# Two transformer blocks on eight cores: the inverse of layer 0's row sums by logarithm and exponential instead of a reciprocal

## The chip, the cores and the metric

The kernel runs on the eight cores of one Trainium2 chip. Every core computes its own part and no core sends anything to another. The metric is the device time in microseconds of the slowest core, and the time of a version is the median of its runs.

## The reference

Four batches of 1024 tokens of width 128 pass two blocks, each an attention and a feed-forward part with a residual and a layer norm behind each. Cut to what matters:

```
x = norm(x + attn0(x))   # 8 heads of 128, 2 key/value heads, keys and values of rank 32, causal softmax
x = norm(x + ffn0(x))    # one 128x128 product of int8-quantised rows and columns
x = norm(x + attn1(x))   # 16 heads of 8, rotary embedding, causal softmax
x = norm(x + ffn1(x))    # ternary weights 128 -> 512 -> 128, exact gelu
```

The change touches attn0 alone. There `probs = softmax(scores)` and `y = probs @ v`. The kernel computes exp(scores - row maximum), multiplies these by v and by ones, and divides the one product by the other. This division is what is changed.

## The kernel before

**Tiles and stages.** Two cores share a batch. Both compute layer 0 for all 1024 tokens; of layer 1 each computes four of the eight row tiles of 128 (slots 0 to 3). Work is cut into 12 groups: groups 0 to 7 are layer 0 (pair of row tiles c = 0 to 3, key/value head g = 0 or 1), groups 8 to 11 are layer 1 (one slot each).

A group runs like this. `max`: PE computes scores (L796) into one of three banks `ps_s`, and DVE takes the row maximum (L1235 with a causal mask, L1238 without) and frees the bank. `split` and `X`: the maxima are negated, transposed and moved by DMA into extra rows of the queries. `exp`: PE computes transposed scores with the maximum subtracted (L812) into one of two banks `ps_st`, and ACT takes the exponential (L847). POOL masks the diagonal tiles (L952). `values`: PE multiplies the probabilities by V and, in layer 0, by a block of ones (L759), so that the accumulator `ps_acc` holds 256 columns of values and 256 columns of sums. `take`: ACT copies the accumulator to `OT` (L854), which has two buffers.

In layer 0 `scale` follows on DVE: a reciprocal of the sums (L1171) and a multiply into `aT0` (L1172). When both groups of a pair are scaled, `Y` on PE multiplies `aT0` by `wvo` (L694), where `wvo` is the product of the values' up-projection and the output projection, copied out of PSUM by DVE. The chain of the pair goes on: residual and statistics (L1105, L1042, L1045), reciprocal root on POOL (L976, L977), norm1 with quantisation, QX, FF, norm2, XT, KS and QS (rotary products), POOL's sums and head masks (own, rot, heads_hi, heads), DMAs that build layer 1's keys and queries (`move QS`), and from there the maxima of layer 1. The tail is layer 1's output projection and its MLP with gelu on ACT, for which ACT changes its table and changes back. For small products with a name (the rounds: Y, X, FF, SUM and so on) there are two banks `ps_pt`.

**What sets the order.** Every engine has one queue in order. A planner, `engine_orders()`, writes all five queues before the kernel is built: it runs a list of steps over assumed costs (`COST`), and where several steps are ready on an engine it takes the one with the greatest weight plus `BONUS` (by the step's name) plus `EARLY` (by name and number). `KEEP_WARM` adds bf16 matmuls of 512 columns (L776) ahead of named rounds; their result is overwritten. Their counts add up to 40.

Of the kernel before, what the change touches and what calls it, by code (L numbers as in the profile page):

```python
# [145 lines left out]
def mlp_slots(first):  # L146
# [26 lines left out]
    "own": (('pool', 1000),), "rot": (('pool', 855),), "hi": (('act', 462),), "lo": (('dve', 645),), "heads": (('pool', 600),),  # L173
    "heads_hi": (('pool', 1250),), "gelu": (('act', 1350),), "exp_back": (('act', 2025),), "split": (('dve', 480),),
    "norm1": (('dve', 2304),), "norm2": (('dve', 260),), "norm3": (('dve', 260), ('pool', 420)), "norm4": (('dve', 286),),
    "rhs": (('dve', 2040),), "abs": (('act', 960),), "ternary": (('pool', 1875),),
# [242 lines left out]
def two_blocks(nc, xT_d, xr_d, packA_d, packB_d, rope_d, b2_d, qrows_d, krows_d, out_d):  # L419
    ctx = ExitStack()  # L420
    with ctx:
# [895 lines left out]
```

## Time and profile before

| what | us |
|---|---|
| median of three runs | 243.65 (243.45 to 244.92) |
| the profiled execution's own time | 245.17 |
| its span, core 2, the slowest | 243.5 |
| spans of the eight cores | 237.3 to 243.5 |

The profile is of one execution on the slowest core. The span runs from the first to the last instruction; the execution's own time is 1.67 us longer. PE is TensorE's matmul, PEld its weight load, DVE VectorE, ACT ScalarE, POOL GpSimd, SP the DMA queue. In the timeline a row is: start in us, duration in us, engine, line, operation, output and inputs, count, and in brackets the idle time before it with what ended it. DVE and PE rows whose releaser is another instruction of DVE mean that PE waited for a place or a result in DVE's queue. "issue" is time for which the profile shows no releaser.

### The profile page before, as it was taken

The page shows a single profiled execution, that of the slowest core. Times are in us where ns is not written, and L with a number is a line of the kernel's source. Part 1 is how long each engine was busy: PE and PEld are TensorE (multiplying, and loading weights), DVE is VectorE, ACT ScalarE, POOL GpSimd, SP SyncE. Part 2 cuts the span into 40 slices and gives each one's busy share as a digit, 9 for nine tenths or more (in the row PEclk, how much of TensorE's full clock was granted, in tenths as well). Part 3 has the DMA queues.
Part 4 walks back from the last instruction along what each step waited for, and adds up shares of the span by engine and source line. Part 5 has one row for each costly group of instructions (what it writes and reads, how often), then busy time and mean ns, then how long its engine had stood idle before and what let it go on. Part 6 is the DMA issues. An engine that isn't in the chain of part 4 may idle for free.

```text
span 243.5 us, 5682 instructions; the slowest of 8 cores (237.3 to 243.5 us)
## 1 busy us (share of the span) xinstructions
PE 219.0 (90%) x1985; PEld 135.7 (56%) x1992; DVE 180.0 (74%) x563; ACT 122.4 (50%) x238; POOL 76.4 (31%) x130
## 2 busy tenths in 40 slices
PE   6887897989779998979999897999989999999783
PEld 3454465655348554655575455657646656554652
DVE  1299999689998899989989858898828887310441
ACT  2224535316334544435556344475565777768731
POOL 7200202948511651406061322325631111120331
PEclk9799999599997999999999998899999999999999
DMA  6930085220000001230223022100022200000000
GB/s 156 288 31 3 4 261 149 57 66 1 5 1 0 14 2 50 57 77 17 53 71 79 19 72 70 43 4 0 3 67 59 74 5 2 3 3 0 13 22 11
DMA packets 9931, 11.64 MB, mean 48 GB/s; under 512 B 2466, under 2 KB 7458, under 8 KB 9762
## 3 DMA queue, kind: packets, MB, share of 16 engines
q1 hardware_dynamic: 9808, 11.06, 18.0%
q0 software_dynamic: 96, 0.23, 0.7%
q8 instruction: 16, 0.26, 0.4%
q14 instruction: 11, 0.09, 0.1%
HBM read 4.59 MB, written 0.26 MB: 20 GB/s over the span
## 4 chain that ended last, share of the span: by engine, by line
PE 64%; DVE 20%; issue 9%; ACT 3%; DMA 2%; POOL 0%; POOLq 0%; SPq 0%; DVEq 0%; ACTq 0%
PE ps_st L812 15%; PE ps_s L796 15%; PE ps_acc L759 10%; PE ps_acc L752 8%; DVE scratch L1235 5%; DVE OT L1171 4%; PE ps_pt L694 2%; DMA xT<-xT_in 2%; DVE mx L1238 2%; PE ps_pt L776 2%; PE ps_pt L713 2%; PE ps_pt L709 2%; PE ps_pt L735 1%; PE ps_pt L662 1%; PE ps_pt L740 1%
## 5 line engine op out<-in xcount | busy, mean ns | idle before, releaser
L847 ACT ACTIVATE probs<-ps_st 128x512 f32<-128x512 f32 x152 | 84.5, 596 | 57.5 <-PE ps_st L812 56.9
L1235 DVE CUSTOM_DVE_ANT_0 scratch<-ps_s,causal 128x256 bf16<-128x256 f32 (+3 forms) x128 | 63.5, 517 | 7.3 <-PE ps_s L796 6.1
L1238 DVE TENSOR_REDUCE mx<-ps_s 128x1 f32<-128x512 f32 x64 | 43.9, 685 | 10.9 <-PE ps_s L796 10.5
L952 POOL TENSOR_SCALAR_AFFINE_SELECT probs<-probs 128x512 f32<-128x512 f32 (+1 forms) x40 | 21.7, 544 | 92.5 <-ACT probs L847 92.2
L796 PE MATMUL ps_s<-KT,queries 96*128 96x512 f32 (+2 forms) x96 | 34.7, 424 | 4.3 <-DVE mx L1238 2.2
L812 PE MATMUL ps_st<-queries,KF 102*128 102x512 f32 x80 | 33.2, 450 | 1.7 <-ACT probs L847 1.7
L796 PE MATMUL ps_s<-KF,queries 100*128 100x512 f32 (+1 forms) x96 | 33.2, 401 | 1.1 <-DVE mx L1235 1.0
L812 PE MATMUL ps_st<-queries,KT 98*128 98x512 f32 x72 | 27.4, 430 | 0.8 <-DMA queries<-mrow 0.6
L796 PEld LDWEIGHTS ps_s<-KT,queries 96*128 96x128 f32 x96 | 17.9, 200 | 15.9 <-DVE mx L1238 5.9
L752 PE MATMUL ps_acc<-probs,V 128*9 128x128 f32 x640 | 24.4, 275 | 0.0
L796 PEld LDWEIGHTS ps_s<-KF,queries 100*128 100x128 f32 x96 | 16.9, 193 | 11.0 <-issue 4.6
L759 PE MATMUL ps_acc<-probs,V 128*32 128x256 f32 (+1 forms) x320 | 22.8, 377 | 0.0
L759 PE MATMUL ps_acc<-probs,ones 128*32 128x256 f32 (+1 forms) x320 | 22.1, 368 | 0.0
L812 PEld LDWEIGHTS ps_st<-queries,KF 102*128 102x128 f32 x80 | 14.7, 194 | 9.9 <-ACT probs L847 6.8
L752 PEld LDWEIGHTS ps_acc<-probs,V 128*9 128x9 f32 x640 | 13.9, 90 | 10.2 <-issue 8.4
L976 POOL TENSOR_SCALAR var<-mv 128x2 f32<-128x2 f32 (+1 forms) x16 | 4.0, 250 | 44.2 <-DVE mv L1045 44.0
L812 PEld LDWEIGHTS ps_st<-queries,KT 98*128 98x128 f32 x72 | 13.8, 201 | 4.9 <-ACT probs L847 2.3
L854 ACT ACTIVATE OT<-ps_acc 128x512 f32<-128x512 f32 x12 | 7.2, 598 | 18.0 <-PE ps_acc L759 15.8
L1171 DVE RECIPROCAL OT<-OT 128x256 f32<-128x256 f32 x8 | 14.0, 1746 | 0.0
L759 PEld LDWEIGHTS ps_acc<-probs,ones 128*32 128x32 f32 x320 | 10.5, 113 | 5.8 <-issue 0.5
L759 PEld LDWEIGHTS ps_acc<-probs,V 128*32 128x32 f32 x320 | 7.4, 111 | 10.1 <-issue 7.8
L977 POOL TENSOR_TENSOR rstd<-var,minus_half 128x2 f32<-128x2 f32 (+1 forms) x16 | 10.2, 639 | 1.3
(144 smaller groups left out, 281.1 us busy)
## 6 DMA issues: line engine op xcount, KB each, us to landing
queries<-QHLm SPq DMA_DIRECT2D x48, 64.0 KB, 2.0
queries<-QHL SPq DMA_DIRECT2D x24, 64.0 KB, 2.5
KF<-QHL SPq DMA_DIRECT2D x48, 32.0 KB, 1.8
rope<-rope_in SPq DMA_DIRECT2D x1, 1024.0 KB, 7.3
packB<-packB_in SPq DMA_DIRECT2D x1, 965.0 KB, 9.4
xT<-xT_in SPq DMA_DIRECT2D x2, 256.0 KB, 6.0
xr<-xr_in SPq DMA_DIRECT2D x1, 512.0 KB, 13.0
packB<-packB_in SPq DMA_DIRECT2D x1, 512.0 KB, 4.2
```

Of the source, the lines that this page charges most:

```text
L694: last = pe.matmul(pt[:, col(t)], aT0[:, arg % 2, g, t, :], wvo[:, g, :], start=(g == 0), stop=(g == KV0 - 1))
L752: last = pe.matmul(acc[BLOCK * j:BLOCK * j + HD1 + 1, P * u:P * u + P], V1[:, i, HU * u + j, :], pr[:, P * j:P * j + P], start=(u == 0 and ...
L759: last = pe.matmul(acc[BLOCK * j:BLOCK * j + LAT, at + n0:at + n0 + n], w, pr[:, n * k:n * k + n], start=(u is not None and i == 0 and at ...
L796: pe.matmul(ps_s[m % S_RING][:, 0:wide], q, k, start=True, stop=True).then_inc(s_full, 1)
L812: pe.matmul(out[:, :], k, q, start=True, stop=True).then_inc(st_full, 1)
L847: act.activation(probs[:, e % PROBS_RING, :], ps_st[e % ST_RING][:, :], ACT.Exp, scale=SCALE[GROUPS[E_STEPS[e][0]][0]]).then_inc(st_free, 1)
L854: act.activation(OT[:, G % 2, :], ps_acc[G % ACC_RING][:, :], ACT.Copy).then_inc(acc_free, 1)
L952: return pool.affine_select(out=view, in_=view, compare_op=ALU.is_ge, fill=0.0, base=0, pattern=[[0, heads], [1, P]], channel_multiplier=-1)
L977: pool.tensor_tensor(rstd[:, k, 0:tiles], var[:, k, 0:tiles], minus_half[:, 0:tiles], ALU.pow).then_inc(rstd_ready, 1)
L1171: then(dve.reciprocal(sums, sums))
L1235: dve.tensor_tensor_reduce(out=scratch[:, m % 2, 0:w], in0=src, in1=(causal0, causal1)[l][:, 512 - w:512], scale=1.0, scalar=LOWEST, op0=A ...
L1238: dve.reduce_max(dst, src, axis=AX.X).then_inc(s_free, 1)
```

## The change

The reciprocal of the row sums s of a group (128x256) becomes: y = exp(-ln(s)) by two activations on ACT, with a new tile `inverse`; then two multiplies on POOL, s*y and o*y (o is the value half of `OT`), in place; then one scalar_tensor_tensor on DVE, (s*y - 2) * (o*y). This is -o*y*(2 - s*y), a Newton step with the sign turned, and `wvo` is negated where it is copied out of PSUM. The step `scale` has three stages now (ACT, POOL, DVE) in place of one, handed on by three semaphores.

ACT's tables are loaded by hand: one with logarithm and exponential at the start, gelu's and back at the places where the tables changed before. So there are four loads as before.

With it go new numbers in the planner's tables: costs (`scale`, `XT`, `V1`, `Z`, `own`, `abs`, `WVO`), bonuses (`scale` +3000, `take` +20000, `Q` +20000, `hi` +63000, `norm3` -40000 and smaller ones), nine new `EARLY` entries, and the warming matmuls: KS 3 loses its one, X 0, QX 2, XT 1 and QX 0 get 1, 2, 1 and 3, 46 in all.

The first piece is on DVE, the second on ACT, the third on POOL, the fourth the copy of WVO on DVE, the last the planner's cost of the step.

```
-                    sums = OT[:, arg % 2, PAIR:]
-                    dve.wait_ge(acc_free, arg + 1)
-                    then(dve.reciprocal(sums, sums))
-                    dve.tensor_tensor(aT0[:, c % 2, g, :, :].rearrange("p t n -> p (t n)"), OT[:, arg % 2, 0:PAIR], sums, ALU.mult).then_inc(scaled, 1)
+                    dve.wait_ge(refined, 2 * arg + 2)
+                    dve.scalar_tensor_tensor(aT0[:, c % 2, g, :, :].rearrange("p t n -> p (t n)"), OT[:, arg % 2, PAIR:], 2.0, OT[:, arg % 2, 0:PAIR],
+                                             ALU.subtract, ALU.mult).then_inc(scaled, 1)
...
+                elif a[0] == "scale":
+                    G = a[1]
+                    act.wait_ge(acc_free, G + 1)
+                    act.activation(inverse[:, G % 2, :], OT[:, G % 2, PAIR:], ACT.Ln).then_inc(log_done, 1)
+                    act.wait_ge(log_done, G + 1)
+                    act.activation(inverse[:, G % 2, :], inverse[:, G % 2, :], ACT.Exp, scale=-1.0).then_inc(inverse_done, 1)
...
+                elif kind == "part" and a[0] == "scale":
+                    G = a[1]
+                    pool.wait_ge(inverse_done, G + 1)
+                    for half in (OT[:, G % 2, PAIR:], OT[:, G % 2, 0:PAIR]):
+                        pool.tensor_tensor(half, half, inverse[:, G % 2, :], ALU.mult).then_inc(refined, 1)
...
-                    take(name, arg, dve.tensor_copy(wvo[:, :, :], pt[:, 0:KV0 * D].rearrange("p (g n) -> p g n", g=KV0)))
+                    take(name, arg, dve.tensor_scalar(wvo[:, :, :], pt[:, 0:KV0 * D].rearrange("p (g n) -> p g n", g=KV0), -1.0, None, ALU.mult))
...
-    "scale": (('dve', 780),), "Y": (('pe', 870), ('dve', 1150), ('pool', 910)), "QX": (('pe', 110), ('act', 270)),
+    "scale": (('act', 800), ('pool', 1200), ('dve', 480)), "Y": (('pe', 870), ('dve', 1150), ('pool', 910)),
```

DVE's queue around scale 0, before the change (`qr` and `rsb` are the copies of the rounds RHS and RSB, `wsc` those of SUM, `ISA` rows are the masked maximum of L1235 and the reading of its result):

```order
L1235 ISA scratch,mx<-ps_s,causal 128x512
L1235 ISA mx 128x1
L1171 RECIPROCAL OT<-OT 128x256
L1172 TENSOR_TENSOR aT<-OT 128x256
L1083 COPY qr<-ps_pt 128x128
L1085 COPY rsb<-ps_pt 128x128
L1235 ISA scratch,mx<-ps_s,causal 128x384
L1235 ISA mx 128x1
L1087 TENSOR_SCALAR wsc<-ps_pt 128x2
```

And in the changed kernel, from the row behind the copy of `qr` on:

```order
L1258 ISA scratch,mx<-ps_s,causal 128x512
L1258 ISA mx 128x1
L1109 COPY rsb<-ps_pt 128x128
L1111 TENSOR_SCALAR wsc<-ps_pt 128x2
L1113 TENSOR_SCALAR wsc<-wsc 128x2
L1114 TENSOR_SCALAR wsc<-wsc 128x2
L1258 ISA scratch,mx<-ps_s,causal 128x384
L1258 ISA mx 128x1
L1258 ISA scratch,mx<-ps_s,causal 128x512
L1258 ISA mx 128x1
L1261 TENSOR_REDUCE mx<-ps_s 128x1
L1194 SCALAR_TENSOR_TENSOR aT<-OT 128x256
```

The copies and SUM stood behind the two instructions of scale 0; now its single instruction (L1194) stands behind them and three maxima further down.

PE's queue up to round Y 1 (`aT`), before; the first three rows are the end of group 3's last value batch, and round FF 0 stands right ahead of that batch:

```order
L759 MATMUL ps_acc<-probs,V 32x128 x4
L759 MATMUL ps_acc<-probs,ones 32x256 x4
L759 MATMUL ps_acc<-probs,ones 32x128 x4
L796 MATMUL ps_s<-KT,queries 128x256
L796 MATMUL ps_s<-KT,queries 128x512
L812 MATMUL ps_st<-queries,KT 128x512 x2
L796 MATMUL ps_s<-KT,queries 128x256
L812 MATMUL ps_st<-queries,KT 128x512
L694 MATMUL ps_pt<-wvo,aT 128x128 x4
L796 MATMUL ps_s<-KT,queries 128x512
```

And in the changed kernel, from the row behind the three maxima that follow FF 0 (its round stands right ahead of them):

```order
L817 MATMUL ps_st<-queries,KT 128x512 x2
L764 MATMUL ps_acc<-probs,V 32x256 x4
L764 MATMUL ps_acc<-probs,ones 32x256 x4
L817 MATMUL ps_st<-queries,KT 128x512
L801 MATMUL ps_s<-KT,queries 128x512
L817 MATMUL ps_st<-queries,KT 128x512
L801 MATMUL ps_s<-KT,queries 128x256
L764 MATMUL ps_acc<-probs,V 32x256 x4
L764 MATMUL ps_acc<-probs,ones 32x256 x4
L801 MATMUL ps_s<-KT,queries 128x512
L801 MATMUL ps_s<-KT,queries 128x256
L699 MATMUL ps_pt<-wvo,aT 128x128 x4
```

Y 1 has moved down PE's queue: between FF 0 and it there are now seven maxima (L801), four matmuls of `ps_st` (L817) and two value batches (L764).

ACT's queue around the take of group 0, before:

```order
L900 ACTIVATE tern,wsc<-packB 128x512 x2
L854 ACTIVATE OT<-ps_acc 128x512
L847 ACTIVATE probs<-ps_st 128x512 x3
L854 ACTIVATE OT<-ps_acc 128x512
L835 ACTIVATE mrow<-ps_pt 16x128
L847 ACTIVATE probs<-ps_st 128x512 x11
```

And in the changed kernel:

```order
L916 ACTIVATE tern,wsc<-packB 128x512 x2
L863 ACTIVATE OT<-ps_acc 128x512
L856 ACTIVATE probs<-ps_st 128x512
L909 ACTIVATE inverse<-OT 128x256
L911 ACTIVATE inverse<-inverse 128x256
L856 ACTIVATE probs<-ps_st 128x512 x3
L863 ACTIVATE OT<-ps_acc 128x512
L840 ACTIVATE mrow<-ps_pt 16x128
L909 ACTIVATE inverse<-OT 128x256
L911 ACTIVATE inverse<-inverse 128x256
```

The logarithm (L909) and the exponential (L911) of group 0 stand one exponential behind its take, those of group 1 one small copy behind its take.

## Rows read from the trace of the kernel before

**Rows 1.** Cores: span and mean granted TensorE clock of two of the eight.
```profile
core 2: 243.5 us, clock 0.964
...
core 6: 237.3 us, clock 0.990
```

**Rows 2.** Page, parts 1 and 4: busy time by engine; chain by engine.
```profile
PE 219.0 (90%) x1985; PEld 135.7 (56%) x1992; DVE 180.0 (74%) x563; ACT 122.4 (50%) x238; POOL 76.4 (31%) x130
...
PE 64%; DVE 20%; issue 9%; ACT 3%; DMA 2%; POOL 0%; POOLq 0%; SPq 0%; DVEq 0%; ACTq 0%
```

**Rows 3.** Windows: five stretches of layer 0, columns in the first line.
```profile
core 2: us, PE busy (x) PEld busy (x) DVE busy (x) ACT busy (x) POOL busy (x), PEclk, DMA share, GB/s
36.00:66.00 30.00, 26.39 (x230) 15.92 (x229) 26.10 (x74) 14.06 (x29) 18.40 (x21) 0.89 0.23 59
66.00:90.00 24.00, 21.79 (x194) 14.29 (x196) 21.77 (x70) 9.52 (x19) 7.53 (x14) 0.93 0.02 4
90.00:112.00 22.00, 19.98 (x186) 12.66 (x180) 20.36 (x48) 9.47 (x19) 6.42 (x10) 1.00 0.22 56
112.00:131.00 19.00, 18.93 (x186) 11.75 (x180) 17.29 (x74) 11.29 (x24) 8.18 (x13) 1.00 0.21 52
131.00:152.00 21.00, 18.64 (x171) 10.47 (x171) 16.50 (x43) 9.20 (x17) 4.81 (x7) 0.97 0.23 58
```

**Rows 4.** Groups by line and shape: xcount, busy us, mean ns, idle before.
```profile
L1171 DVE RECIPROCAL OT<-OT 128x256 f32<-128x256 f32 x8 | 14.0, 1746 | 0.0
...
L1172 DVE TENSOR_TENSOR aT<-OT 128x256 f32<-128x256 f32 x8 | 4.9, 608 | 0.3
...
L1114 DVE SCALAR_TENSOR_TENSOR r<-xq,sl,x 128x128 f32<-128x128 f32 x8 | 2.5, 349 | 0.1
...
L835 ACT ACTIVATE packA<-ps_pt 128x256 f32<-128x256 f32 x4 | 1.5, 385 | 0.7 <-PE ps_pt L709 0.5
...
L854 ACT ACTIVATE OT<-ps_acc 128x512 f32<-128x512 f32 x12 | 7.2, 598 | 18.0 <-PE ps_acc L759 15.8 <-PE ps_acc L752 2.2
...
L1024 POOL TENSOR_TENSOR tern<-tern,b 128x128 f32<-128x128 f32 x4 | 1.8, 454 | 2.1 <-DVE tern L1053 2.1
...
L776 PE MATMUL ps_pt<-causal,ident_b 128*128 128x512 bf16 x33 | 9.1, 380 | 0.9 <-issue 0.3 <-ACT QHL L894 0.3 <-DVE tern L1142 0.2
```

**Rows 5.** Timeline of PE: its eight longest idle times of 36 to 152.
```profile
41.70 0.59 PE L680 MATMUL ps_pt<-wsc,ones 128*128 128x2 f32 x2 [1.66 <-DVE qr L1083]
...
50.58 1.31 PE L796 MATMUL ps_s<-KT,queries 96*128 96x512 f32 x3 [0.81 <-DVE mx L1235]
...
66.82 0.71 PE L796 MATMUL ps_s<-KT,queries 96*128 96x256 f32 x2 [1.42 <-DVE mx L1238]
...
72.58 1.83 PE L694 MATMUL ps_pt<-wvo,aT 128*128 128x128 f32 x7 [1.24 <-issue]
...
93.85 0.45 PE L796 MATMUL ps_s<-KT,queries 96*128 96x384 f32 x1 [0.78 <-DVE mx L1238]
...
109.28 1.16 PE L694 MATMUL ps_pt<-wvo,aT 128*128 128x128 f32 x8 [1.24 <-DVE packA L1130]
...
134.87 0.50 PE L796 MATMUL ps_s<-KF,queries 100*128 100x512 f32 x1 [1.02 <-DVE mx L1235]
...
150.40 1.64 PE L694 MATMUL ps_pt<-wvo,aT 128*128 128x128 f32 x8 [1.29 <-issue]
```

**Rows 6.** Lines 1171 and 1172: times min/median/max in ns, first and last start.
```profile
L1171 DVE RECIPROCAL OT<-OT x8: 1739/1748/1753, 39.3 to 147.8; 128x256 f32<-128x256 f32 x8
...
L1172 DVE TENSOR_TENSOR aT<-OT x8: 424/425/1174, 41.1 to 149.5; 128x256 f32<-128x256 f32 x8
```

**Rows 7.** Timeline of DVE and POOL behind one reciprocal.
```profile
47.23 1.74 DVE L1171 RECIPROCAL OT<-OT 128x256 f32<-128x256 f32 x1
...
48.81 1.09 POOL L1018 TENSOR_TENSOR packB<-packB,tern 128x512 f32<-128x512 f32 x1
...
49.01 1.17 DVE L1172 TENSOR_TENSOR aT<-OT 128x256 f32<-128x256 f32 x1
```

More of the change, by code:

```diff
@@ L166 @@
     "WQ": (('pe', 720), ('dve', 200)), "K": (('pe', 860), ('act', 480), ('dve', 540)), "QD": (('pe', 870), ('act', 480), ('dve', 600)),
-    "V": (('pe', 1080), ('act', 384)), "WVO": (('pe', 590), ('dve', 330)), "RHS": (('pe', 60), ('dve', 156)),
+    "V": (('pe', 1080), ('act', 384)), "WVO": (('pe', 590), ('dve', 297)), "RHS": (('pe', 60), ('dve', 156)),
     "RSB": (('pe', 220), ('dve', 200)), "SUM": (('pe', 110), ('dve', 340)), "X": (('pe', 88), ('act', 160)), "F": (('pe', 344), ('dve', 650)),
-    "scale": (('dve', 780),), "Y": (('pe', 870), ('dve', 1150), ('pool', 910)), "QX": (('pe', 110), ('act', 270)),
[3 rows of a table removed]
[L173 to L176, printed above, removed]
+    "scale": (('act', 800), ('pool', 1200), ('dve', 480)), "Y": (('pe', 870), ('dve', 1150), ('pool', 910)),
[3 rows of a table added]
+    "O": (('pe', 870), ('dve', 740), ('pool', 740)), "own": (('pool', 720),), "rot": (('pool', 855),), "hi": (('act', 462),),
+    "lo": (('dve', 645),), "heads": (('pool', 600),), "heads_hi": (('pool', 1250),), "gelu": (('act', 1350),), "exp_back": (('act', 2025),),
+    "split": (('dve', 480),), "norm1": (('dve', 2304),), "norm2": (('dve', 260),), "norm3": (('dve', 260), ('pool', 420)),
+    "norm4": (('dve', 286),), "rhs": (('dve', 2040),), "abs": (('act', 1440),), "ternary": (('pool', 1875),),
 }
@@ L392 @@
     "X": 40000, "F": 60000, "ternary": 60000, "XT": 0, "Z": -100000, "split": 60000, "WVO": 10000, "abs": 5000, "V1": 60000, "norm1": -20000,
-    "KS": 20000, "scale": 60000, "FF": 5000, "norm2": 3000, "Y": 9000, "V": 5000, "norm4": 200000, "norm3": 40000, "lo": 40000,
-    "heads": -10000, "SUM": -5000, "gelu": 10000, "QX": 60000, "A1": -20000, "XT3": 40000, "own": -10000, "rot": 60000, "take": 20000,
-    "Q": -8000, "hi": -63000, "O": 17000,
[3 rows of a table added]
 }
@@ L507, in two_blocks @@
         OT = sb("OT", [P, 2, 512])
+        inverse = sb("inverse", [P, 2, PAIR])
         rsum = sb("rsum", [P, 2, 16])
@@ L835, in copy_out, with load_table @@
                 act.activation(dst, src, ACT.Copy).then_inc(free_sem(name, arg), 1)
+            def load_table(number):
+                act.add_instruction(mybir.InstLoadActFuncSet(name=nc.get_next_instruction_name(), act_func_set_id=number, ins=[], outs=[]))
+            load_table(LOG_EXP_SET)
             act.wait_ge(warm_ready, 1)
@@ L911, in _ @@
                     act.wait_ge(const_done, 1)
+                    load_table(GELU_SET)
                     act.activation(table[:, :], minus_half[:, 0:1], ACT.Gelu)
                 elif a[0] == "exp_back":
+                    load_table(LOG_EXP_SET)
                     act.activation(table[:, :], minus_half[:, 0:1], ACT.Exp)
```

6 lines of the change are left out of this document (4 added, 2 removed), and 12 rows, old and new, of tables (BONUS, COST, EARLY).

## The prediction

> **What bounds the kernel now.** I read the cores first, then the page's busy times and its chain, then windows, groups and the idle times of PE. The profiled execution took 245.17 us, with 243.5 us of span on core 2 and 1.67 us around it. Core 2 has a granted clock of 0.964, core 6 0.990, with 237.3 us of span [rows 1]: 0.036 x 243.5 = 8.8 us against 0.010 x 237.3 = 2.4 us of full-clock time lost, a difference of 6.4 us where the spans differ by 6.2. So the slowest core is, to a good part, the one whose PE clock fell most.
>
> PE is busy for 90% of the span and holds 64% of the chain that ended last; DVE is busy for 74% and holds 20% [rows 2]. The change lies in layer 0, from 36 to 152 us. The five windows add up to 105.7 us of PE and 102.0 us of DVE in 116 us [rows 3]: two engines nearly full, and PE idle for 10.3 us. ACT has 54 us there and POOL 45. Eight idle times of PE make 1.66 + 0.81 + 1.42 + 1.24 + 0.78 + 1.24 + 1.02 + 1.29 = 9.46 of these 10.3 us [rows 5]. There are also eight reciprocals, one per group of layer 0, of 1.746 us each, from 39.3 to 147.8 us [rows 4, 6]. The first idle time ends 2.4 us after the first reciprocal's start, the last one 2.6 us after the last's. One between, in full: DVE takes the reciprocal at 47.23, its multiply at 49.01 for 1.17 us, and only then the maxima that free a score bank; PE stands from 49.77 to 50.58 [rows 5, 7]. Four of the eight are such waits for a bank of the ring of three (released by mx), one is SUM behind the copy of qr, which is queued on DVE right behind scale 0, and three (1.24, 1.24, 1.29 us) are round Y (line 694), which needs the scaled output itself.
>
> **What goes.** Per group DVE loses the reciprocal (14.0 us for eight) and the multiply (4.9 us for eight, 0.608 us mean) [rows 4]. It gets one scalar_tensor_tensor of 128x256 with both inputs in SBUF. At half that width the operation takes 0.349 us [rows 4] and the plain multiply at full width 0.425 us in the median [rows 6]; bounds 0.35 and 0.61 us, taken 0.48. DVE: 18.9 - 8 x 0.48 = 15.1 us less, so 87 of 116 us in these stretches. DVE's load stops to be the other bound.
>
> What PE gets of it: a step of 0.48 us leaves the ring of three banks no time to run dry, so the four bank waits (0.81 + 1.42 + 0.78 + 1.02 = 4.03 us) should go. SUM's 1.66 us goes by order: the copies and SUM stand ahead of scale 0 now. The three Y waits (3.77 us) hang on latency, which gets longer. Before: reciprocal plus multiply, 2.2 us. After: logarithm and exponential on ACT, 0.385 us each by the copy of 128x256 [rows 4], 0.77; two multiplies on POOL, between 0.454 us (128x128) [rows 4] and 1.09 us (128x512) [rows 7], by the line between them 0.67 each, 1.33; 0.48 on DVE; some 0.1 for each of four handings over, an estimate. Together 3.0 us. But the order moves Y: between FF 0 and Y 1 there stand 7 maxima, 4 score matmuls for exponentials and 2 value batches, where 3 maxima, 3 score matmuls and one value batch stood; the group's own last values, from which the latency counts, stand ahead of FF 0 now. At 0.44 us for a matmul of 512 columns (three in 1.31 us [rows 5]) that is 11 x 0.44 = 4.8 us and the values on top, more than 3.0. I take the Y waits as mostly gone: of 9.46 us, 8.5 go. Bounds: 5.7 (no Y wait shortened) and 10.3 (all idle time of PE in layer 0).
>
> **What comes.** PE: the counts of the warming matmuls go from 40 to 46. Busy 9.1 us for 33 recorded is 0.28 us each [rows 4], so 6 x 0.28 = 1.7 us; bounds 0 (all in idle time) and 6 x 0.38 = 2.3.
>
> ACT: 8 x 0.77 = 6.2 us and eight waits between logarithm and exponential. Its cover is that it is busy for 50% of the span [rows 2]. But the pair mostly stands directly behind the take (0.598 us [rows 4]), so an exponential of layer 0 finds ACT closed for 1.5 us where it was 0.6, while PE has only two banks for such scores. Bounds 0 and 8 x 0.9 = 7.2 us; taken 0.3 a group, 2.4 us, since maxima and values stand between in PE's order.
>
> POOL: 8 x 1.33 = 10.6 us on an engine with 45 of 116 us. The masks queue behind these pairs, and the value matmuls wait for the masks; the pair also waits for ACT in POOL's queue. Ahead of FF 1's reciprocal root POOL now has heads_hi, heads and scale 4. Covered by POOL's idle time, except where a mask falls behind: 0 to 8 x 1.33; taken 0.5 us together. The table loads stay four, one at the start, three in the tail, in the places where they were: nothing. WVO's multiply by -1 in the place of a copy: nothing.
>
> One row speaks against the change: DVE's multiply took 1.17 us beside a POOL multiply that began 0.2 us before it and ended at 49.90, against 0.425 us alone [rows 6, 7]. So a DVE instruction with two SBUF inputs can wait for POOL, and the new one has two. The eight before came to 4.9 us in place of 8 x 0.425 = 3.4, 1.5 us of such waits; with more POOL work perhaps 2 to 3 us on DVE, which has 29 us free in these stretches after the change. I charge no more than the 0.5 us above. The Trainium skill, "SBUF — State Buffer", on who interferes with whom, says that such a pair excludes each other for a whole instruction, and that whichever starts first goes on; the trace agrees in its 1.17 us. By it a wait of up to 1.09 us could stand at all eight steps, 8.7 us of DVE time, and the sum would still be bounded by PE.
>
> **Clock.** The stretches lost 0.11 x 30 + 0.07 x 24 + 0.03 x 21 = 5.6 us of full-clock time on core 2 [rows 3]: part of the time PE was at 1.2 instead of 2.4 GHz, in three of the four windows in which it had idled. Fewer idle times should give back some; between 0 and 5.6 us. Core 6 lost only a part of this, so I take 1.5 us.
>
> **The sum.** -8.5 + 1.7 + 2.4 + 0.5 - 1.5 = -5.4 us. Against the profiled execution's own time that is 239.8 us. It stood 1.5 us above the median of the runs shown, 243.65 us; against that median the forecast is 238.2 us, 2.2% faster. A measurement of this kernel tells about 1% from no change.
>
> **Rivals.**
> *Given back (no change).* The eight idle times go, and PE waits for ACT instead, since take, logarithm and exponential stand in a row: at 0.7 us a group 5.6 us in place of 2.4. With the Y waits left (only 5.7 us gone), no clock gained: -5.7 + 1.7 + 5.6 + 0.5 = +2.1, and with the gaps gone but the clock unchanged -8.5 + 7.8 = -0.7: 243.0 to 245.8, put at 243.5. For it: the ring of two. Against: ACT waits for PE far more than PE for ACT in the rows read; none of the eight idle times has ACT as its releaser [rows 5].
>
> *POOL's queue holds the masks (slower).* Each pair on POOL waits for ACT with the masks behind it, so the values of a group stand. Wait for inverse (0.9) plus the pair (1.33) is 2.2 us, less 1 us of other PE work: 1.2 us a group, 9.6 us, as much as the reciprocals cost. Then -8.5 + 1.7 + 2.4 + 9.6 = +5.2 at worst; with half the groups hit, -8.5 + 1.7 + 2.4 + 4.8 + 3.8 (the Y waits are back, since their chain goes through the same queue) = +4.2. From 0.6 us a group it is slower. Priced at 248. For it: the queue is in order. Against: POOL is 31% busy.
>
> *All of it.* PE's idle goes whole, ACT is hidden, the clock stays up: -10.3 + 1.7 - 5.6 = -14.2, 229.5 us. Against: 10 us of gain would leave no new wait at all.
>
> *The tables.* If each logarithm and exponential needed a load of its own, sixteen loads on ACT would outweigh all. The compiled order of the changed kernel has four loads, so this is almost excluded. The Trainium skill, "ScalarE: Activation LUTs", on table sets, puts exp and ln into one common set, at one load.
>
> **How the numbers follow.** Forecast's case (235.5 to 241.2) 0.60; all of it, or near (below 235.5) 0.10; given back 0.17; POOL's queue 0.12; tables 0.01. Faster by over 1% (under 241.2): 0.70. Within 1%: 0.17. Slower by over 1%: 0.13. For 8 in 10 the range is 233.0 to 244.5: it leaves out the far part of the full gain (0.06) and most of the slower case (0.12).
>
> **What would show it.** Right: no RECIPROCAL; DVE some 165 us busy; scalar_tensor_tensor near 0.48 us, some of them stretched; PE's idle times behind a scale step gone from 36 to 152, PE busy over 94% of these stretches, PEclk at 1.0 there. Wrong: PE's value matmuls waiting for POOL masks, ACT as the releaser of ps_st for over 5 us, DVE standing at the new line for POOL, or Y rounds still behind a wait of 1 us. Wrong in size: if PE is busier by more than 1.7 us without the clock having fallen.

## The result and the profile after

| kernel | median, us | range, us | ratio to before, 95% interval |
|---|---|---|---|
| before, beside it | 243.88 | 243.45 to 244.92 | 1 |
| changed | 235.0 | 234.29 to 235.98 | 0.9633 (0.9581 to 0.9684) |
| changed, measured again on another occasion | 235.89 | 234.8 to 237.0 | 0.9685 (0.9634 to 0.9736) |

The change is 8.9 us faster, 3.7%. Every interval and ratio here compares runs of one state only: a kernel on eight cores has a second, slower state (the cores of a die at a lower granted clock), and runs in it, or over 1.5% above the fastest of their kernel, are left out. The mean span of all eight cores over the runs is a measure with less scatter than the slowest core: it is 239.5 to 239.7 us for the kernel before on three chips, and 231.8 us for the changed kernel in both measurements. The profiled executions took 245.17 and 234.29 us, 10.9 less, and the spans of the slowest core 243.5 and 232.6.

The page of the changed kernel, its first line, part 1 and the chain by engine, to be read against [rows 2]:

```profile
span 232.6 us, 5723 instructions; the slowest of 8 cores (230.5 to 232.6 us)
...
PE 216.9 (93%) x1998; PEld 133.4 (57%) x1998; DVE 168.0 (72%) x555; ACT 127.9 (55%) x254; POOL 88.0 (38%) x146
...
PE 75%; DVE 8%; issue 6%; SPq 4%; ACT 3%; DMA 1%; POOL 0%; POOLq 0%; DVEq 0%; ACTq 0%
```

DVE's part of the chain has fallen from 20% to 8%, PE's has risen from 64% to 75%. DVE is 12.0 us less busy, ACT 5.5 and POOL 11.6 more.

Three cores (span, mean granted clock), against [rows 1]:

```profile
core 0: 230.5 us, clock 0.999
...
core 3: 232.6 us, clock 0.990
...
core 4: 231.1 us, clock 0.984
```

The eight spans lie between 230.5 and 232.6 us, where before they lay between 237.3 and 243.5: the slowest is 10.9 us earlier and the fastest 6.8.

Windows of layer 0, the columns as in [rows 3]. Layer 0's last value matmuls start 8.4 us earlier than before (137.1 against 145.5), round Y 3 starts 7.6 us earlier (142.8 against 150.4 [rows 5]), and layer 1 is mixed in, so the two stretches can't be cut at exactly the same work; 143 in place of 152 is the cut that fits best:

```profile
core 3: us, PE busy (x) PEld busy (x) DVE busy (x) ACT busy (x) POOL busy (x), PEclk, DMA share, GB/s
36.00:66.00 30.00, 27.17 (x257) 16.44 (x249) 23.14 (x77) 16.16 (x34) 22.37 (x26) 0.94 0.26 65
66.00:90.00 24.00, 24.00 (x227) 14.80 (x217) 22.23 (x72) 13.77 (x29) 12.51 (x20) 1.00 0.06 14
90.00:112.00 22.00, 21.06 (x201) 13.53 (x200) 20.77 (x67) 10.82 (x23) 8.72 (x13) 1.00 0.20 53
112.00:131.00 19.00, 18.77 (x169) 11.44 (x170) 17.22 (x63) 11.13 (x23) 8.70 (x13) 1.00 0.23 59
131.00:143.00 12.00, 11.63 (x132) 6.47 (x125) 7.15 (x24) 6.15 (x12) 4.24 (x7) 1.00 0.29 76
```

About the same work takes 107 us in place of 116. PE was busy for 105.7 of them and is for 102.6; idle 10.3 and now 4.4. So the 9 us are 5.9 of idle time and some 3 of PE time, though PE has warming matmuls to do that it did not have. The granted clock goes with the second part: 1.0 in four of the five windows, 0.94 in the first, so 0.06 x 30 = 1.8 us of full-clock time lost where it was 5.6.

The cut can be tried by work instead of by time. From the first product of round Y 0 to the start of the last one of round Y 3, first the kernel before and then the changed one:

```profile
L694 PE MATMUL ps_pt<-wvo,aT x32: 272/275/552, 52.6 to 151.6; 128*128 128x128 f32 x32
...
L699 PE MATMUL ps_pt<-wvo,aT x32: 272/275/347, 53.5 to 143.6; 128*128 128x128 f32 x32
```

That is 99.0 us and now 90.1, 8.9 less. On the other seven cores it was 97.4 to 100.0 us and is 90.1 or 90.2. So the gain of this stretch is not a matter of which core was slowest; what makes core 2 the slowest before lies for the most part ahead of Y 0, which starts 4.9 us later there than on core 6. This cut is not exact either, as the Y rounds moved down PE's queue.

The groups of the new instructions, and the warming matmuls:

```profile
L909 ACT ACTIVATE inverse<-OT 128x256 f32<-128x256 f32 x8 | 3.3, 412 | 0.1
...
L911 ACT ACTIVATE inverse<-inverse 128x256 f32<-128x256 f32 x8 | 3.3, 417 | 0.3
...
L1001 POOL TENSOR_TENSOR OT<-OT,inverse 128x256 f32<-128x256 f32 x16 | 11.4, 733 | 12.8 <-ACT inverse L911 12.6
...
L1194 DVE SCALAR_TENSOR_TENSOR aT<-OT 128x256 f32<-128x256 f32 x8 | 5.7, 710 | 0.2 <-DVE packA L1154 0.2
...
L781 PE MATMUL ps_pt<-causal,ident_b 128*128 128x512 bf16 x46 | 12.8, 382 | 0.6 <-DVE queries L1103 0.3 <-DVE tern L1166 0.2
```

The reciprocal is gone. A pair on ACT costs 0.83 us, a pair on POOL 1.47 by its two means (some 1.42 from start to end), DVE's instruction 0.71 in the mean. The step takes 5.7 us of DVE where it took 18.9, 13.2 less; the forecast had 15.1.

PE's idle times of over 0.3 us from 36 to 143, in the form of [rows 5]:

```profile
41.35 0.39 PE L801 MATMUL ps_s<-KT,queries 96*128 96x256 f32 x1 [1.29 <-DVE mx L1258]
...
52.05 0.47 PE L817 MATMUL ps_st<-queries,KT 98*128 98x512 f32 x1 [0.37 <-DMA queries<-mrow]
...
64.78 0.50 PE L801 MATMUL ps_s<-KT,queries 96*128 96x512 f32 x1 [0.73 <-DVE mx L1258]
...
102.21 1.13 PE L699 MATMUL ps_pt<-wvo,aT 128*128 128x128 f32 x8 [0.94 <-issue]
```

The eight were four bank waits, SUM and three at round Y. Three of the bank waits (50.58, 93.85 and 134.87) and two of the Y waits are gone. One Y wait is left (0.94 us, Y 2), and one bank wait (64.78, where 66.82 was). The wait at 41.35 is a bank wait in SUM's place: PE no longer stands for SUM for 1.66 us, but for 1.29 us for the maximum that is now queued on DVE behind SUM's four small instructions. Two short waits for the DMA of the maxima (0.29 us, and the 0.37 of the second row) are new.

### The profile page after: what moved, and what is told of

It reads as the page before. It is cut to its first block, busy times and chain, and to the rows that moved or that the text cites. A ratio compares the mean times of both kernels' runs of the same rounds, so it can differ in the third digit from the quotient of the medians.

```text
span 232.6 us, 5723 instructions; the slowest of 8 cores (230.5 to 232.6 us)
## 1 busy us (share of the span) xinstructions
PE 216.9 (93%) x1998; PEld 133.4 (57%) x1998; DVE 168.0 (72%) x555; ACT 127.9 (55%) x254; POOL 88.0 (38%) x146
## 4 chain that ended last, share of the span: by engine, by line
PE 75%; DVE 8%; issue 6%; SPq 4%; ACT 3%; DMA 1%; POOL 0%; POOLq 0%; DVEq 0%; ACTq 0%
PE ps_s L801 16%; PE ps_st L817 16%; PE ps_acc L764 13%; PE ps_acc L757 9%; SPq L608 3%; PE ps_pt L781 3%; DVE scratch L1258 2%; PE ps_pt L714 2%; PE ps_pt L699 2%; PE ps_st L771 2%; PE ps_pt L718 1%; PE ps_pt L740 1%; PE ps_pt L745 1%; PE ps_pt L656 1%; ACT L844 1%
## 5 line engine op out<-in xcount | busy, mean ns | idle before, releaser
L1261 DVE TENSOR_REDUCE mx<-ps_s 128x1 f32<-128x512 f32 x64 | 43.9, 686 | 11.6 <-PE ps_s L801 11.1
L801 PE MATMUL ps_s<-KT,queries 96*128 96x512 f32 (+2 forms) x96 | 32.9, 416 | 3.3 <-DVE mx L1258 2.3
L817 PE MATMUL ps_st<-queries,KF 102*128 102x512 f32 x80 | 33.1, 447 | 1.4 <-ACT probs L856 1.3
L801 PE MATMUL ps_s<-KF,queries 100*128 100x512 f32 (+1 forms) x96 | 33.1, 397 | 0.1
L817 PE MATMUL ps_st<-queries,KT 98*128 98x512 f32 x72 | 26.5, 417 | 1.2 <-DMA queries<-mrow 1.2
L801 PEld LDWEIGHTS ps_s<-KT,queries 96*128 96x128 f32 x96 | 16.6, 194 | 13.5 <-issue 5.3
L764 PE MATMUL ps_acc<-probs,V 128*32 128x256 f32 (+1 forms) x320 | 22.4, 371 | 0.0
L764 PE MATMUL ps_acc<-probs,ones 128*32 128x256 f32 (+1 forms) x320 | 22.1, 368 | 0.0
L801 PEld LDWEIGHTS ps_s<-KF,queries 100*128 100x128 f32 x96 | 16.6, 189 | 9.6 <-DVE mx L1258 3.7
L817 PEld LDWEIGHTS ps_st<-queries,KF 102*128 102x128 f32 x80 | 14.5, 189 | 10.3 <-ACT probs L856 6.6
L757 PEld LDWEIGHTS ps_acc<-probs,V 128*9 128x9 f32 x640 | 13.7, 90 | 10.3 <-issue 7.5
L817 PEld LDWEIGHTS ps_st<-queries,KT 98*128 98x128 f32 x72 | 13.1, 193 | 5.7 <-ACT probs L856 2.5
L1001 POOL TENSOR_TENSOR OT<-OT,inverse 128x256 f32<-128x256 f32 x16 | 11.4, 733 | 12.8 <-ACT inverse L911 12.6
L764 PEld LDWEIGHTS ps_acc<-probs,ones 128*32 128x32 f32 x320 | 10.6, 113 | 5.7 <-issue 0.4
L863 ACT ACTIVATE OT<-ps_acc 128x512 f32<-128x512 f32 x12 | 7.2, 598 | 12.0 <-PE ps_acc L764 10.2
L781 PE MATMUL ps_pt<-causal,ident_b 128*128 128x512 bf16 x46 | 12.8, 382 | 0.6 <-DVE queries L1103 0.3
L764 PEld LDWEIGHTS ps_acc<-probs,V 128*32 128x32 f32 x320 | 7.3, 109 | 10.1 <-issue 7.7
```

What stands on the lines that cost most here:

```text
L757: last = pe.matmul(acc[BLOCK * j:BLOCK * j + HD1 + 1, P * u:P * u + P], V1[:, i, HU * u + j, :], pr[:, P * j:P * j + P], start=(u == 0 and ...
L764: last = pe.matmul(acc[BLOCK * j:BLOCK * j + LAT, at + n0:at + n0 + n], w, pr[:, n * k:n * k + n], start=(u is not None and i == 0 and at ...
L781: pe.matmul(bank(*a)[:, :], ident_b[:, :], causal0[:, 0:256].bitcast(BF16), start=True, stop=True)
L801: pe.matmul(ps_s[m % S_RING][:, 0:wide], q, k, start=True, stop=True).then_inc(s_full, 1)
L817: pe.matmul(out[:, :], k, q, start=True, stop=True).then_inc(st_full, 1)
L863: act.activation(OT[:, G % 2, :], ps_acc[G % ACC_RING][:, :], ACT.Copy).then_inc(acc_free, 1)
```

## The experiments

Each kernel was timed beside the kernel before on the same chip, not always on the chip of the changed kernel's first measurement, so two of them are compared by their ratios too. The expectations speak of two theories. Theory A: the gain is the reciprocals' time in VectorE's queue. Theory B: the new planner numbers, and the order that they make, brought it.

**The step against the order.** The new order and the old arithmetic on DVE; ACT's and POOL's shares are left out, and `wvo` keeps its sign:

```
-                    dve.wait_ge(refined, 2 * arg + 2)
-                    dve.scalar_tensor_tensor(aT0[...], OT[:, arg % 2, PAIR:], 2.0, OT[:, arg % 2, 0:PAIR], ALU.subtract, ALU.mult).then_inc(scaled, 1)
+                    sums = OT[:, arg % 2, PAIR:]
+                    dve.wait_ge(acc_free, arg + 1)
+                    then(dve.reciprocal(sums, sums))
+                    dve.tensor_tensor(aT0[...], OT[:, arg % 2, 0:PAIR], sums, ALU.mult).then_inc(scaled, 1)
```

> The new order of all engines, but the step is again a reciprocal and a multiply on VectorE, at the place where the new kernel has its one instruction; ScalarE's and GpSimd's shares are left out. Theory A: eight holes of about 1.1 us behind the reciprocals are back, 242 to 246 us, ratio 0.99 to 1.01. Theory B: 234 to 238 us, ratio 0.96 to 0.975. If both have a part, about 239 us.

Measured: 247.51 us, ratio 1.014 (1.0102 to 1.0177), 12.5 us above the changed kernel and a little more than theory A gave. Theory B falls for this order: with the reciprocal in it, it is slower than the order of before. The group of the reciprocal and two of PE's idle times:

```profile
L1188 DVE RECIPROCAL OT<-OT 128x256 f32<-128x256 f32 x8 | 14.0, 1744 | 0.2
...
69.55 0.50 PE L801 MATMUL ps_s<-KT,queries 96*128 96x512 f32 x1 [1.93 <-DVE mx L1252]
...
110.94 1.13 PE L699 MATMUL ps_pt<-wvo,aT 128*128 128x128 f32 x8 [1.87 <-issue]
```

The bank waits and Y waits are back, at 1.87 and 1.93 us longer than any in [rows 5].

**The new numbers with the old step.** The kernel before with the new `COST` (but the step's own), `BONUS`, `EARLY` and `KEEP_WARM`:

```
-BONUS, EARLY, KEEP_WARM, COST of before
+BONUS, EARLY, KEEP_WARM, COST of the change
     "scale": (('dve', 780),),
```

> The kernel before with all new planner numbers and warming counts, the step's cost left as it was, so the planner makes yet another order around the reciprocal. Theory A: 242 to 247 us, ratio 0.99 to 1.015. Theory B: under 240 us, ratio below 0.985.

Measured: 249.27 us, ratio 1.0203 (1.0143 to 1.0264). The new numbers alone cost 5.3 us; it is outside what both theories gave. With the reciprocals in place the new numbers lose time; which of them does was not tried.

**Queue time or dependence.** In the changed kernel a reciprocal that nobody waits for:

```
                     dve.scalar_tensor_tensor(aT0[...], ...).then_inc(scaled, 1)
+                    dve.reciprocal(spare[:, :], ones2[:, :])
```

> The changed kernel with a reciprocal of a spare 128x256 tile right behind each scale instruction on VectorE; nothing waits for it, so it is queue time alone, 8 x 1.75 us. If the queue time is what costs: nearly all of the 12.5 us by which the kernel with a reciprocal in this order is slower, 244 to 247 us, ratio 1.00 to 1.015. If the dependence (round Y waiting for a longer step) costs: 236 to 239 us, ratio 0.97 to 0.98.

Measured: 250.1 us, ratio 1.0265 (1.021 to 1.0319), 15.1 us above 235.0 for 13.9 us of added reciprocals, and above what either reading gave. It is queue time: no data went through them. One of PE's idle times there:

```profile
67.86 0.79 PE L803 MATMUL ps_s<-KT,queries 96*128 96x512 f32 x1 [2.53 <-DVE mx L1262]
```

PE waits for a bank of the ring (released by DVE's masked maximum) for 2.5 us. The added cost is greater than the added time. The granted clock of the eight cores is lower as well, between 0.961 and 0.977, which can account for the excess; the two were not taken apart.

**The old numbers with the new step.**

```
-BONUS, EARLY, KEEP_WARM, COST of the change
+BONUS, EARLY, KEEP_WARM, COST of before
     "scale": (('act', 800), ('pool', 1200), ('dve', 480)),
```

> The three-engine inverse with the planner numbers and warming counts of before (only the step's own three costs are new). Theory A, that the gain is the reciprocal's time in VectorE's queue: most of the 8.9 us stays, 235 to 239 us, ratio 0.965 to 0.98, no RECIPROCAL and no idle time of TensorE over 1 us behind a scale step except at round Y, which stands early in this order. Theory B, that the new numbers and the order they make brought it: 242 to 246 us, ratio 0.99 to 1.01.

Measured: 239.5 us, ratio 0.9795 (0.9732 to 0.9858): half of the gain, at the edge of what theory A allowed. Its cores differ (span, clock):

```profile
core 2: 231.6 us, clock 0.998
...
core 6: 238.5 us, clock 0.966
```

A core whose clock did not fall ends at 231.6, as early as in the changed kernel. On core 6 the end is 7 us later, and this is its clock. It fell in three stretches (columns as in [rows 3]):

```profile
36.00:60.00 24.00, 21.82 (x187) 13.44 (x188) 17.77 (x63) 13.29 (x28) 15.44 (x19) 0.86 0.34 92
60.00:80.00 20.00, 18.10 (x143) 11.53 (x141) 16.74 (x51) 10.52 (x23) 11.03 (x16) 0.91 0.03 6
...
112.00:130.00 18.00, 16.13 (x142) 10.46 (x136) 14.95 (x58) 9.01 (x19) 6.32 (x11) 0.91 0.25 64
```

That is 3.4, 1.8 and 1.6 us of full-clock time, 6.8 together. The second holds round QX 0 (line 702), the third QX 2. PE on core 6 around QX 0:

```profile
62.17 0.61 PE L763 MATMUL ps_acc<-probs,ones 128*32 128x256 f32 x8
...
64.52 0.27 PE L702 MATMUL ps_pt<-ident_b,qb 128*128 128x128 bf16 x2 [1.74 <-DVE qb L1208]
...
65.68 1.10 PE L763 MATMUL ps_acc<-probs,ones 128*32 128x256 f32 x8
```

PE stands for 1.74 us, until DVE has quantised the rows (`qb`). The value matmuls with ones behind that took 0.61 us for eight ahead of it; now they take 1.10 us: PE is at 1.2 GHz. But core 2 stands as long at the same place, and its clock stays at 1.00:

```profile
60.63 0.27 PE L702 MATMUL ps_pt<-ident_b,qb 128*128 128x128 bf16 x2 [1.74 <-DVE qb L1208]
```

All eight cores stand there for 1.72 to 1.74 us, and in the stretch from 60 to 80 us the clock fell on three of them only (0, 3 and 6, to 0.91). So the wait does not bring the clock down by itself; behind it the clock falls on some cores of an execution and not on others, and the time is that of the slowest.

**The old numbers and the new warming.** The kernel of the last experiment with one table exchanged:

```
-KEEP_WARM of before (40)
+KEEP_WARM of the change (46: X 0, QX 2, XT 1, QX 0 are new, KS 3 is gone)
```

> The three-engine inverse in the old numbers' order, with the new warming counts alone added (46, the five at QX 0 and QX 2 stand where this order had idle times of 1.74 and 1.52 us). If the new numbers' 4.5 us are lost clock behind these idle times: the granted clock of the slowest cores rises from 0.966 to 0.985 or more and the time falls from 239.5 to 236 to 237.5 us, ratio 0.968 to 0.975. If they are order alone: 239 to 241 us, ratio 0.978 to 0.987.

Measured: 235.97 us, ratio 0.9695 (0.9636 to 0.9753), as expected if lost clock was the matter, beside the changed kernel's 235.89 and 0.9685. Two of its cores, and PE around the same round:

```profile
core 0: 234.1 us, clock 0.997
...
core 6: 232.3 us, clock 0.997
```

```profile
61.56 0.82 PE L780 MATMUL ps_pt<-causal,ident_b 128*128 128x512 bf16 x3
...
63.27 0.28 PE L702 MATMUL ps_pt<-ident_b,qb 128*128 128x128 bf16 x2 [0.89 <-DVE qb L1208]
...
64.23 0.61 PE L763 MATMUL ps_acc<-probs,ones 128*32 128x256 f32 x8
```

Three warming matmuls fill 0.8 us ahead of QX 0, the idle time is 0.89 us, and eight value matmuls take 0.61 us behind it: PE stays at 2.4 GHz. All eight cores of this execution have 0.996 or more, also in the stretch from 36 to 60 us. By the medians 3.5 of the 4.5 us between the old and the new numbers came back, by the ratios 2.4 of 2.7 to 4.0 us, with intervals that overlap a little; the granted clocks are the clear part. What came back is the slowest core's: the mean of all cores' spans is 232.9 us without the warming and 232.6 with it. Cores whose clock held anyway (0.995 or more) end at 231.7 us in the mean without it and at 232.3 with it, so they pay 0.6 us, and the cores that would have fallen save up to 7. So what the old numbers lacked for the slowest core is mostly warming. By the slowest core the costs, bonuses and due times of the planner are worth nothing that this comparison can tell (0.9695 against 0.9685), by the mean of the cores 0.8 us (232.6 against 231.8).

**The warming in the new order.** The changed kernel with the counts of before:

```
-KEEP_WARM of the change (46)
+KEEP_WARM of before (40)
```

> The changed kernel with the warming matmuls of before, 40 in place of 46, nothing else. My sum charged 1.7 us for the six: then 233.3 us, ratio 0.956. Rival, that they keep the granted clock up or stand in idle time: 235 to 237.5 us, ratio 0.963 to 0.974, with a lower granted clock in some stretch of layer 0.

Measured: 234.64 us, ratio 0.9619 (0.9583 to 0.9656). In the new order the six are worth nothing. They cost 0.4 us by the medians, 0.3 to 1.6 by the two ratios of the changed kernel and 0.6 by the mean of all cores, all of it inside the scatter. The place where the old numbers' order stood for 1.74 us (QX 0) shows 0.51 us here. The same table of counts is worth 2.4 to 3.5 us of the slowest core in one order and nothing in the other.

**GpSimd's share left out.** The Newton step is missing in this kernel: the inverse is exp(-ln(s)) as ScalarE's tables give it.

```
-                    for half in (OT[:, G % 2, PAIR:], OT[:, G % 2, 0:PAIR]):
-                        pool.tensor_tensor(half, half, inverse[:, G % 2, :], ALU.mult).then_inc(refined, 1)
+                    pass
...
+                    dve.tensor_tensor(aT0[...], OT[:, arg % 2, 0:PAIR], inverse[:, arg % 2, :], ALU.mult).then_inc(scaled, 1)
```

> The changed kernel without the Newton step: GpSimd's two multiplies are left out, and VectorE multiplies the values by exp(-ln(s)) directly, at the same place; the inverse is that of ScalarE's tables, unrefined, and wvo keeps its sign. Theory A with GpSimd's share hidden: nothing comes back beyond round Y 2's wait and the stretched instructions on VectorE, 234 to 235.2 us, ratio 0.960 to 0.964. Rival, that GpSimd's eight pairs hold masks and rotary sums up: 231 to 233 us, ratio 0.947 to 0.955.

Measured: 235.28 us, ratio 0.967 (0.9619 to 0.972), between the changed kernel's two ratios. The rival's 231 to 233 us are out: POOL's 11.4 us are covered, to within about 1 us. That much stays open, as the mean of all cores' spans is 230.8 us in place of 231.8, and the profiled slowest core carries a wait of its own that no core of the changed kernel's two profiles has (1.34 us there at most):

```profile
44.19 0.95 PE L801 MATMUL ps_s<-KT,queries 96*128 96x512 f32 x2 [3.14 <-issue]
```

Round Y 2 still waits for 0.94 us here, without any pair on POOL.

**GpSimd's share doubled.**

```
+                    for k in range(2):
+                        then(pool.tensor_tensor(spare[:, :], ones2[:, :], ones2[:, :], ALU.mult))
```

The spare tile is filled first, so the first matmul starts 0.27 us later (1.52 in place of 1.25 us); this holds for the next experiment too.

> The changed kernel with a second pair of 128x256 multiplies on a spare tile behind each pair on GpSimd, 8 x 1.6 us or so in its queue, with nothing that waits for them but what is queued behind. If GpSimd's share is covered: up to 236.5 us, ratio below 0.970. If masks and statistics behind the pairs are at the edge, as the rival of the prediction had it: 239 us or more, ratio over 0.98.

Measured: 239.57 us, ratio 0.9836 (0.978 to 0.9893), 3.7 us above the changed kernel beside it. POOL and PE near the end of layer 0:

```profile
140.90 1.42 POOL L1005 TENSOR_TENSOR OT<-OT,inverse 128x256 f32<-128x256 f32 x2 [3.55 <-ACT inverse L914]
...
142.29 1.39 POOL L1007 TENSOR_TENSOR spare<-ones 128x256 f32<-128x256 f32 x2
...
143.75 1.22 POOL L974 TENSOR_SCALAR_AFFINE_SELECT probs<-probs 128x512 f32<-128x512 f32 x2
...
144.49 1.04 PE L760 MATMUL ps_acc<-probs,V 128*9 128x128 f32 x16 [1.77 <-issue]
```

The mask begins when the spare pair is done, and the first value matmuls of layer 1's group (line 760) stand for 1.77 us, against 0.29 in the changed kernel's row for the same matmuls. All eight cores have this wait. Behind it the clock falls; on the slowest core it is 0.84 from 143 to 165 us (columns as in [rows 3]):

```profile
143.00:165.00 22.00, 20.43 (x199) 14.27 (x199) 16.90 (x58) 11.07 (x22) 8.54 (x15) 0.84 0.10 25
```

Where the changed kernel has 1.00, this loses 0.16 x 22 = 3.5 us of full-clock time, so the longer wait itself (1.5 us) is the smaller part of the cost. This is the slower rival's mechanism, at twice the load: the change itself stays on the safe side of it, by less than one more pair.

**ScalarE's share doubled.**

```
+                    for k, f in enumerate((ACT.Ln, ACT.Exp)):
+                        act.wait_ge(spare_done, 2 * G + k)
+                        act.activation(spare[:, :], ones2[:, :], f).then_inc(spare_done, 1)
```

> The changed kernel with a second logarithm and exponential of a spare tile behind each pair on ScalarE, nothing waits for them: 8 x 0.9 us more in ScalarE's queue. My sum charged 0.3 us a group for the first pair: then 237.4 us, ratio 0.973. If ScalarE's time is covered, as the trace of the changed kernel suggests: under 235.6 us, ratio 0.963 to 0.966. If the second pair is where the cover ends: over 238 us.

Measured: 237.06 us (236.69 to 237.56, three runs), ratio 0.9735 (0.9689 to 0.9782), 2.1 us above 235.0 and 1.2 by the second measurement's ratio and by the mean of all cores. Two idle times of PE that the changed kernel has not:

```profile
71.24 0.50 PE L820 MATMUL ps_st<-queries,KT 98*128 98x512 f32 x1 [0.42 <-ACT probs L859]
...
143.06 0.50 PE L820 MATMUL ps_st<-queries,KF 102*128 102x512 f32 x1 [0.58 <-ACT probs L859]
```

Both wait for an exponential. With the later start taken off, 0.9 to 1.8 us are left: a pair more costs PE 0.1 to 0.2 us of its 0.9. What the first pair costs can't be tried by leaving it out, as the step needs it.

**The shared access of DVE and POOL.** In the changed kernel's trace round Y 2's wait stands behind this pair of rows:

```profile
100.83 0.99 POOL L1016 TENSOR_TENSOR krot<-packA 128x384 f32<-128x384 f32 x1 [0.31 <-DVEq L1156]
...
100.85 1.26 DVE L1194 SCALAR_TENSOR_TENSOR aT<-OT 128x256 f32<-128x256 f32 x1 [0.15 <-DVE packA L1154]
```

DVE's instruction took 1.26 us beside a POOL sum that began 0.02 us earlier. The sum is one that the kernel before has as well; in the kernel without the Newton step DVE's multiply takes 1.27 us beside it, so the stretch does not come from the new pairs. Its eight, min/median/max:

```profile
L1194 DVE SCALAR_TENSOR_TENSOR aT<-OT x8: 393/590/1258, 42.4 to 141.5; 128x256 f32<-128x256 f32 x8
```

Four waits on POOL, each ahead of the instruction that ran beside a scale step (`rot` 1, `heads_hi` 2, and the ternary steps (0, 3) and (1, 2)):

```
+                    if s == 1:
+                        pool.wait_ge(scaled, 6)
...
+                    if s == 2:
+                        pool.wait_ge(scaled, 7)
...
+                    if (k, n) in ((0, 3), (1, 2)):
+                        pool.wait_ge(scaled, 2 + k)
```

> The changed kernel with four waits on GpSimd for VectorE's scale instruction (group 1, 2, 5 and 6) ahead of the SBUF-reading instruction that ran beside it. If those overlaps stretch it: all eight scale instructions take 0.39 to 0.43 us in place of up to 1.26, the idle times of TensorE at about 64.8 and 102.2 us shrink by 0.5 to 0.9 us each, and the time is 234 us, ratio 0.957 to 0.962. If the stretch has another cause, they stay stretched. If GpSimd's delay costs as much: ratio 0.963 to 0.97.

Measured: 234.31 us, ratio 0.9608 (0.9561 to 0.9655); three runs lie between 233.42 and 234.31, and the fourth, 237.09, is not in the ratio. All eight of DVE's instructions (line 1200 here), and the same place:

```profile
L1200 DVE SCALAR_TENSOR_TENSOR aT<-OT x8: 393/420/426, 42.6 to 141.5; 128x256 f32<-128x256 f32 x8
...
101.87 0.43 DVE L1200 SCALAR_TENSOR_TENSOR aT<-OT 128x256 f32<-128x256 f32 x1 [0.15 <-DVE packA L1160]
...
102.37 1.01 POOL L1018 TENSOR_TENSOR krot<-packA 128x384 f32<-128x384 f32 x1 [1.52 <-DVE aT L1200]
```

All take 0.42 us; the idle times at 64.78 and 102.21 are gone, as expected. The time is 0.7 us less, which the intervals alone do not tell from none. The mean of all cores' spans tells more: 230.2 us in the three runs, 231.05 in the fourth, and 231.07 to 232.7 in the ten runs of the changed kernel, 231.8 in the mean. So the four waits are worth 1.6 us, or 1.4 with the fourth run. In this trace the wait for the maxima's DMA at 53.15 is 0.93 us in place of 0.37, and one of 0.54 at 99.05 is new, so part is given back.

**Both small gains, and the changed kernel again.**

```
+the four waits on GpSimd
-KEEP_WARM of the change (46)
+KEEP_WARM of before (40)
```

The expectation of the first, and that of the second, which is the changed kernel without an edit:

> The four waits on GpSimd together with the 40 warming matmuls of before. If both are worth what their runs showed (0.6 and 0.4 us): 233.5 to 234.3 us, ratio 0.956 to 0.960, under the changed kernel beside it. If both were scatter: as the changed kernel, ratio 0.962 to 0.965.

> The changed kernel itself once more, on the chip and beside the runs of the next three, as their measure: 235 us, ratio 0.963.

Measured on one chip: 233.9 us (232.52 to 234.56, six runs), ratio 0.9601 (0.9547 to 0.9654), and for the changed kernel 235.89 us (234.8 to 237.0, six runs), ratio 0.9685. Every run of the one is below every run of the other, 2.0 us in the medians, 0.8%. It is the fastest kernel of this study. PE's idle times of over 0.3 us in its layer 0 are:

```profile
41.70 0.58 PE L801 MATMUL ps_s<-KT,queries 96*128 96x256 f32 x1 [1.29 <-DVE mx L1264]
...
64.71 0.27 PE L703 MATMUL ps_pt<-ident_b,qb 128*128 128x128 bf16 x2 [0.84 <-DVE qb L1215]
```

and one of 0.35 us at 42.63. The first is the bank wait at the start of the second pair, which the changed kernel has as well. Of the 2.0 us the two edits' own medians would give 1.1. By the mean of all cores it is 230.4 against 231.8 us, 1.4 us, and the four waits alone gave 1.4 to 1.6: they are enough for the whole difference, and the warming counts add nothing to them.

## Why the prediction was right, and where it was off

The direction, the mechanism and the range held: 235.0 lies in 233.0 to 244.5. The size was too small, 5.4 us forecast, 8.9 measured (7.7 to 10.2 by the interval).

*The reciprocals hold PE up by their queue time.* Shown twice: put back into the same order they cost 12.5 us, and as spare work 15.1. The prediction read 9.46 us of idle time off the trace as the most that could go, with 10.3 us for all idle time. Those 10.3 us bound what can go in idle time, and not the gain: PE's own time shrank too, as its clock rose. One microsecond of reciprocal cost 0.9 to 1.1 us of the kernel in the new order.

*"Of 9.46 us, 8.5 go."* Of the eight waits 2.96 us are left (1.29 + 0.73 + 0.94), so 6.5 went. The forecast then charged 2.9 us of new waits for ACT and POOL, of which the trace of layer 0 shows none over 0.3 us. The two errors cancel: the sum's idle terms are -8.5 + 2.4 + 0.5 = -5.6 us, and idle time fell by 5.9. That these agree is luck. The miss of the sum lies in PE's own time: the forecast had 1.7 - 1.5 = +0.2 us, and 3.1 us went.

Two of the three Y waits went as the moved order had it. SUM's 1.66 us did not go "by order": 1.29 came back as the bank wait at 41.35, for the maximum behind SUM's own instructions. Y 2's stayed, and not for the longer latency: the pair on POOL was done at 98.80, and DVE's instruction began only at 100.85 and was then stretched. With the stretch taken away the wait is gone. Three of the four bank waits went as forecast; behind the one that is left (64.78) stands a scale instruction of 1.19 us beside a POOL multiply, and it is gone too when the stretch is.

*DVE's instruction, 0.48 us with bounds of 0.35 and 0.61.* It is 0.42 us alone and 0.71 in the mean, above the upper bound. The prediction saw that POOL's work would stretch it, by 2 to 3 us on DVE, which is what it came to (5.7 - 8 x 0.42 = 2.3), and held it to be covered. It was not: it costs 0.7 us by the medians and 1.4 to 1.6 by the mean of the cores, through the Y 2 wait and the bank wait at 64.78. The Trainium skill, "SBUF — State Buffer", on who interferes with whom, says that a VectorE instruction with two SBUF inputs and a GpSimd instruction that reads SBUF exclude each other; the rows agree: with POOL held back it took 0.42 us at all eight places.

*Warming, +1.7 us.* This term was too large: in the new order the six cost 0.4 us by the medians, 0.6 by the mean of the cores, and nothing in the pair of kernels with the four waits. The prediction read them as work in PE's queue; its lower bound, all of it in idle time, was nearer.

*Clock, -1.5 us.* The term that missed most on the slowest core: in layer 0 alone 3.8 us of full-clock time came back, and the windows behind it, 0.98 from 152 to 220 us before, stand at 1.00 in the corresponding stretch. For an average core it was right: over all cores and runs the full-clock time lost was 3.6 to 4.0 us before, by chip, and is 2.1. That the slowest core is the one whose clock fell, as the first paragraph read it, was the right reading, and it was not carried into the sum: the forecast was for the slowest core, and took what an average core might get.

*ACT, +2.4 us, and POOL, +0.5 us.* POOL's share costs nothing to within about 1 us. ACT's can't be taken apart from the rest; a second pair costs 0.9 to 1.8 us where the forecast's 0.3 us a group would be 2.4, and the idle times of the changed kernel show none that waits for ACT for more than 0.3 us in layer 0. I hold its true cost to be nearer to zero, which is argued and not shown.

*The rivals.* Given back to ACT: no, PE's waits for ACT did not take the place of the old ones. POOL's queue: the mechanism exists and was seen at double load. The tables: four loads of 1.283 us, as before. "All of it", 229.5 us: not reached. Of the signs of being wrong one nearly stood there, Y 2 behind a wait of 0.94 us; and the clock in the first window is 0.94 and not the 1.0 that was to be seen.

Left open: what the new warming counts would be worth in the kernel before, with its reciprocals, and which of the new counts does the work in the old order (half of core 6's loss lay ahead of QX 0, from 36 to 60 us). Neither was run. So how much of the 8.9 us needs the new arithmetic is shown for the new order, and not for the order of before with warming added.

## What to carry to other kernels

An instruction that PE does not need can still set PE's time through the queue in front of the instructions PE does need: look for idle times that end a fixed time behind it, and count what a lower clock adds to them, on the slowest core, as a term of its own size. Work moved to another engine is free only up to the point where something that is waited for stands behind it: here one pair on GpSimd cost nothing to within 1 us, and a second one 3.7 us. Count instructions that share an access path between two engines at their stretched length, and try whether one wait on the engine with time to spare takes the stretch away. Where the slowest of eight cores is the metric, look at the mean of all cores too: it tells small gains from scatter, and it shows whether an edit made all cores faster or only kept some from falling back.

## What the runs showed of the hardware that was not expected

- The new table of warming counts, with five of its matmuls ahead of two waits, was worth 3.5 us in one order of the same work (239.5 to 235.97 us; lowest granted clock of a core in the profiled executions 0.966 and 0.996) and nothing in another order, where the wait at the same place was 0.51 in place of 1.74 us.
- The same wait of 1.74 us stood on all eight cores of one execution, and the clock behind it fell on three of them (0.91 from 60 to 80 us) and stayed at 1.00 on five.
- A wait of 1.77 us ahead of layer 1's first value matmuls, where the changed kernel has 0.29, went with a granted clock of 0.84 in place of 1.00 from 143 to 165 us: 3.5 us of full-clock time lost with 1.5 us more of wait.
- A logarithm of 128x256 on ScalarE took 0.412 us and an exponential 0.417, 0.83 us for what VectorE's reciprocal took 1.746 us for. The two functions shared one table: no load stood between them.
- An instruction of VectorE that began 0.02 us after a GpSimd sum of 0.99 us took 1.26 us in place of 0.42, nearly the other's whole time and its own.
